# Half of one inverse's chunks finished on ScalarE and GpSimd, and an output turned by quarter-array products

## The diff under test

Layer 1: even chunks are finished as before. For odd chunks the mixing weights are without the identity (kept in `dw`, made in the normalisation), ScalarE writes relu(sum + bias) to one of four buffers, and GpSimd adds that to x. Statistics of a chunk are taken three chunks later. Layer 3: each 128 x 128 transpose becomes four f32 products of a 64 x 64 piece of x (as weights) with a 64 x 64 identity, one in each quarter of the array; the two halves of the rows go to two banks, so both banks serve one unit, each turn waits for the copy before it, and one copy gathers from both banks.

```diff
--- before.py
+++ after.py
@@ -431,6 +431,8 @@
                                           None, ALU.mult))
                 if layer == 1:
                     eng.scalar_tensor_tensor(wcs[:, 0:P], wc[:, :], nscale[:, 0:1], ident[:, :], ALU.mult, ALU.add)
+                    eng.tensor_scalar(dw[:, 0:P], wc[:, :], nscale[:, 0:1], None, ALU.mult)
+                    eng.tensor_scalar(dw[:, P:2 * P], wc[:, :], nscale[:, 1:2], None, ALU.mult)
                     ch.link(eng.scalar_tensor_tensor(wcs[:, P:2 * P], wc[:, :], nscale[:, 1:2], ident[:, :],
                                                      ALU.mult, ALU.add))
                 else:
@@ -1088,7 +1090,17 @@
 
             UNITS = CHUNKS if layer == 3 else 0
             UNIT_LAG = 4
-            psum_read = added if layer == 1 else gelu_done
+            rectified, pool_added = S("rectified"), S("added_by_pool")
+
+            def plain(n):
+                return layer == 1 and n % 2 == 1
+
+            def psum_read(n):
+
+                if layer == 3:
+                    return gelu_done, n + 1
+                return (rectified if plain(n) else added), n // 2 + 1
+
 
             def columns(n):
                 e, m = divmod(n, CPI)
@@ -1162,18 +1174,26 @@
                     def _(eng):
                         eng.memset(w2s[:, :], 0.0).then_inc(S("taps_cleared"), 1)
                         eng.wait_ge(S("taps_cleared"), 1)
+                        for n in range(1, CHUNKS, 2):
+                            eng.wait_ge(rectified, n // 2 + 1)
+                            act = ACTT[n // 2 % 4].rearrange("p (h j) -> p h j", j=2)
+                            eng.tensor_tensor(columns(n), columns(n), act, ALU.add).then_inc(pool_added, 1)
 
                 @block.tensor
                 def _(eng):
                     def turn_out(v):
                         e, group, half = unit(v)
                         eng.wait_ge(added, (v // 2 + 1) * 2)
-                        if v >= 2:
-                            eng.wait_ge(out_copied, v - 1)
+                        if v:
+                            eng.wait_ge(out_copied, v)
                         x = X[:, e * HW:(e + 1) * HW].rearrange("p (h j) -> p j h", j=J)
                         for jj in range(4):
-                            last = eng.transpose(PS[:, TURN_BANK + v % 2, jj * P:(jj + 1) * P],
-                                                 x[:, group * 4 + jj, half * P:(half + 1) * P], ident[:, :])
+                            for k, hh in ((0, 0), (1, 1), (0, 1), (1, 0)):
+                                at = half * P + hh * HALF
+                                last = eng.matmul(PS[OF_X[hh], TURN_BANK + k, jj * HALF:(jj + 1) * HALF],
+                                                  x[OF_X[k], group * 4 + jj, at:at + HALF],
+                                                  ident[OF_X[k], k * HALF:(k + 1) * HALF],
+                                                  start=True, stop=True)
                         last.then_inc(out_turned, 1)
 
                     def make_waves(ws, part):
@@ -1200,10 +1220,11 @@
                     def add_x(n):
 
                         if n >= NBANK:
-                            eng.wait_ge(psum_read, n - NBANK + 1)
+                            eng.wait_ge(*psum_read(n - NBANK))
                         at = n // CPI * P
+                        weights = dw if plain(n) else wcs
                         for k in range(2):
-                            last = eng.matmul(bank(n)[OF_X[k]], wcs[OF_X[k], at + k * HALF:at + (k + 1) * HALF],
+                            last = eng.matmul(bank(n)[OF_X[k]], weights[OF_X[k], at + k * HALF:at + (k + 1) * HALF],
                                               columns(n)[OF_X[k]], start=True, stop=False)
                         last.then_inc(x_mixed, 1)
 
@@ -1246,13 +1267,21 @@
                         eng.wait_ge(out_turned, v + 1)
                         if v >= OUTS:
                             eng.wait_ge(sent[v % OUTS], v // OUTS * 16)
-                        copy(OUT_T[v % OUTS], PS[:, TURN_BANK + v % 2, :]).then_inc(out_copied, 1)
+                        copy(OUT_T[v % OUTS].rearrange("p (j k c) -> p k j c", j=4, k=2),
+                             PS[:, TURN_BANK:TURN_BANK + 2, 0:4 * HALF].rearrange("p k (j c) -> p k j c", j=4))\
+                            .then_inc(out_copied, 1)
 
                     for g in (0, 1):
                         deal(copy, g)
                     for w in range(WAVES):
                         wave_out(eng, copy, 0, w)
                     for n in range(CHUNKS):
+                        if plain(n):
+                            eng.wait_ge(summed, n + 1)
+                            if n >= 8:
+                                eng.wait_ge(pool_added, n // 2 - 3)
+                            eng.activation(ACTT[n // 2 % 4], PS[:, n % NBANK, :], ACT.Relu,
+                                           bias=cbias[:, n // CPI:n // CPI + 1]).then_inc(rectified, 1)
                         if layer == 3:
                             eng.wait_ge(summed, n + 1)
                             if n >= 4:
@@ -1283,7 +1312,7 @@
                                .then_inc(added, 1)
 
                     def measure(n):
-                        eng.wait_ge(added, n + 1)
+                        eng.wait_ge(pool_added if plain(n) else added, n // 2 + 1)
                         eng.bn_stats(stats[:, n * 6:n * 6 + 6], columns(n))
 
                     for g in (2, 3):
@@ -1292,9 +1321,10 @@
                         wave_out(eng, eng.tensor_copy, 1, w)
                     for n in range(CHUNKS + LAG if layer == 3 else CHUNKS):
                         if layer == 1:
-                            finish(n)
-                            if n:
-                                measure(n - 1)
+                            if not plain(n):
+                                finish(n)
+                            if n >= LAG:
+                                measure(n - LAG)
                             continue
                         if n >= LAG:
                             finish(n - LAG)
@@ -1302,7 +1332,8 @@
                         if w:
                             wave_out(eng, eng.tensor_copy, 1, w)
                     if layer == 1:
-                        measure(CHUNKS - 1)
+                        for n in range(CHUNKS - LAG, CHUNKS):
+                            measure(n)
```

## What the kernel has to compute

```python
x = x + L0(_gn(x))    # spline activation, per channel
x = x + L1(_gn(x))    # relu(low-mode DCT/DFT filter + x @ W.T + b)
x = x + L2(_gn(x))    # row scan: relu(conv_row(row + carry) + b)
x = x + L3(_gn(x))    # gelu(low-mode FFT filter + x @ w + b)
```

```python
return jax.nn.relu(v_out + w)                 # L1, w = x @ W.T + b
return jax.nn.gelu(x_filt + x_conv)           # L3
```

## Baseline

| what | value |
|---|---|
| time, median of 3 | 1124.74 us (1124.53 to 1125.42) |
| profiled execution: its time, its span | 1124.61 us, 1122.8 us |
| granted TensorE clock, by core | 0.980 to 0.985 |
| busy: TensorE, VectorE, ScalarE, GpSimd | 1059.0, 824.1, 735.0, 374.4 us |
| first inverse, 546 to 632 us: busy TensorE, VectorE, ScalarE, GpSimd | 83.28, 83.20, 29.67, 0.00 us |
| 1000 to 1122 us (third layer's inverse): the same | 119.30, 53.87, 89.28, 0.00 us |

### Profiler output for the unedited kernel

One profiled execution on the slowest core, in us unless ns is written; L12 is line 12 of the kernel. 1 busy time (PEld: TensorE's weight loads), 2 busy tenths in 40 slices (PEclk: granted clock), 3 DMA queues, 4 the chain that ended last, 5 costly groups with the idle time before them and its releaser, 6 DMA issues. The chain is left out here.

```text
span 1122.8 us, 23671 instructions; the slowest of 8 cores (1116.7 to 1122.8 us)
## 1 busy us (share of the span) xinstructions
PE 1059.0 (94%) x9798; PEld 528.2 (47%) x9798; DVE 824.1 (73%) x1527; ACT 735.0 (65%) x835; POOL 374.4 (33%) x520
## 2 busy tenths in 40 slices
PE   4699999999999999979899899999999998899998
PEld 3333233222222224756566355555555554566665
DVE  5889999999999998965699745555555556544443
ACT  4499999999999997541443144555455542367776
POOL 6244455465766650000000044444444444000000
PEclk9999999999999999999999999999999998799999
DMA  8998888778887862015000020000000000013334
GB/s 240 242 233 209 215 216 222 175 182 189 187 194 177 195 156 75 1 45 184 8 2 2 10 79 1 1 1 1 1 1 1 1 2 1 2 54 127 123 137 165
DMA packets 48795, 113.91 MB, mean 101 GB/s; under 512 B 13952, under 2 KB 14464, under 8 KB 47408
## 3 DMA queue, kind: packets, MB, share of 16 engines
q1 hardware_dynamic: 35568, 78.24, 24.6%
q0 software_dynamic: 13120, 34.16, 13.0%
HBM read 28.47 MB, written 16.78 MB: 40 GB/s over the span
## 5 line engine op out<-in xcount | busy, mean ns | idle before, releaser
L677 ACT ACTIVATE arena<-arena,spline_knots 128x2048 f32<-128x2048 f32 x192 | 366.8, 1993 | 11.5 <-DVE arena L604 11.3
L710 PE MATMUL ps<-arena,w_taps 128*32 128x512 f32 x3072 | 357.5, 600 | 9.7 <-ACT arena L677 7.6
L534 POOL DMA_DIRECT2D arena<-images x256 | 214.4, 845 | 180.1 <-DVE arena L604 148.2
L604 DVE TENSOR_SCALAR arena<-arena,spline_knots 128x2048 f32<-128x2048 f32 x192 | 255.9, 1337 | 21.8 <-PE ps L710 12.0
L1489 POOL TENSOR_TENSOR images<-images,arena 64x256 f32<-64x256 f32 (+1 forms) x192 | 133.6, 696 | 277.8 <-ACT arena L1462 267.7
L710 PEld LDWEIGHTS ps<-arena,w_taps 128*32 128x32 f32 x3072 | 88.7, 109 | 258.1 <-issue 177.2
L1550 PE MATMUL ps<-arena,w_taps 128*128 128x130 f32 (+1 forms) x1024 | 182.4, 301 | 2.3
L1430 DVE SCALAR_TENSOR_TENSOR arena<-ps,small,arena 128x128 f32<-128x128 f32 (+1 forms) x256 | 90.2, 352 | 128.0 <-PE ps L1550 127.4
L1550 PEld LDWEIGHTS ps<-arena,w_taps 128*128 128x128 f32 x1024 | 133.4, 190 | 99.4 <-DVE arena L1430 99.4
L1462 ACT ACTIVATE arena<-ps,small 128x520 f32<-128x520 f32 x64 | 44.5, 695 | 153.4 <-DVE arena L1430 149.9
L1206 PE MATMUL ps<-images,wc_scaled 64*64 64x512 f32 x512 | 132.2, 619 | 3.9 <-DVE images L1282 2.0
(11 more groups left out here) (194 smaller groups left out, 1029.0 us busy)
## 6 DMA issues: line engine op xcount, KB each, us to landing
arena<-images SPq DMA_DIRECT2D x256, 128.0 KB, 4.6
arena<-images POOLq DMA_DIRECT2D x256, 128.0 KB, 4.7
images<-in_x SPq DMA_DIRECT2D x64, 256.0 KB, 6.4
out<-arena SPq DMA_DIRECT2D x64, 256.0 KB, 2.0
arena<-in_r_pack SPq DMA_DIRECT2D x8, 1024.0 KB, 6.8
arena<-in_k_pack SPq DMA_DIRECT2D x2, 1024.0 KB, 6.7
w_taps<-in_w SPq DMA_DIRECT2D x40, 4.0 KB, 1.7
w_forward<-in_c_dw POOLq DMA_DIRECT2D x1, 128.0 KB, 2.9
```

The lines of the kernel that those rows point to most:

```text
L534: eng.dma_start(PAIR[k % 2][lane * C:(lane + 1) * C, q * 2 * SC:(q + 1) * 2 * SC], X[q * C:(q + 1) * C, k * 2 * SC:(k + 1) * 2 * SC])\
L604: eng.tensor_scalar(SQ[n % 4].rearrange("p (q n) -> p q n", q=Q), u, ktab[:, at + d:at + d + 1], ktab[:, at + 3 + d:at + 4 + d], ALU.max, ...
L677: eng.activation(SQ[n % 4], SQ[n % 4], ACT.Square, bias=ktab[:, at + 6 + d:at + 7 + d]).then_inc(squared, 1)
L710: last = eng.matmul(PS[q * C:(q + 1) * C, i % 3 * 2 + part, :], diag[:, at:at + C], SQ[n % 4][:, q * SC:(q + 1) * SC], start=(d == 0), sto ...
```

## A guess before measuring

TensorE was taken to set the pace in the third layer and, after the change, in the first inverse. Sum: 1124.7 + 23 (turns) + 6 (first inverse) = 1154 us, less some 5 for overlap: 1149 us, 80% range 1113 to 1166.

## Measured

Slower: a run takes 5.7% more time than it did.

The change made the kernel slower: 1189.92 us (median, 1186.39 to 1197.57) against 1125.08 us before in the same comparison, a ratio of 1.0568 (95% interval 1.0497 to 1.0638). The profiled execution has a span of 1184.5 us, 61.7 us more than before. The stages between the two changed ones keep their length: from the first inverse's last aggregation of statistics to the first turned unit there are 364.7 us before (632.9 to 997.6) and 366.6 us after (658.2 to 1024.8). The loss lies in the two stages that the change touches.

The account below looks back on a forecast made before the run.

Parts of the forecast that it names:

- Two amounts that were taken off: First inverse: perhaps 10 us gained by relieving VectorE; third layer: some 5 us for overlap where turns meet the mixing.
- VectorE leads the first inverse and the change relieves it by 10 us, less 2 for a longer tail: First inverse: VectorE's 82.8 us loses 32 finishes, TensorE then leads at 79 us at most; perhaps 10 us gained, tail 2.
- ScalarE's copies behind rectified chunks hold TensorE up, 4.5 us at each of three segment ends, 14 us: First inverse, segment ends: wave copies queue behind rectifications, ending 6.5 us after chunk 13; TensorE wants them after about 2.
- A turn costs what the wave tables' products cost, 1.14 us: Third layer: 16 quarter products priced like the waves' products, each turn 0.78 to 1.14 us, 23 us more over 64.
- The 5 us that were taken off for overlap of turns and mixing: Third layer: some 5 us subtracted from the 1154 us sum for overlap where turns meet the mixing.
- The copy before has time: Third layer: each turn waits for the previous unit's copy, which has time at a step of 2.16 us; no cost added.
- The other side: Third layer: turns of 0.43 us, ScalarE holds the step near 1.6 us, about 12 us back, 1115 us; faster had 0.27.

## Afterwards

### Why the prediction was wrong

The prediction said slower, 1149 us with a range of 1113 to 1166; the kernel takes 1190, some 65 us more than before where about 24 were forecast: 6 in the first inverse and 18 in the third layer. The profiled executions show 26 for the first inverse, from its first mixing product to its last aggregation of statistics (90.5 to 116.5 us), and 34 for the third layer, from its first turn to its last (121.8 to 156.0). The direction held, and so did the two mechanisms that were named. What failed is the price of TensorE's waits in the first inverse, where half of the waits and the clock were missing, and the wait for the copy of the unit before, which was put at nothing. Two amounts that were taken off came out too large as well.

**The main cause, in two halves.** With the first inverse's change alone the kernel took 1156.14 us against 1124.85 before, with the third layer's change alone 1158.43 us. The first half comes from ScalarE's wave copies, which the change puts behind rectified chunks: when the same kernel copied them at chunks 2 and 3 of each eight and not at 5 and 7, it took 1121.27 us. The second half comes from turning the output by plain f32 products in quarters: a turn grew from 0.78 us (four transposes) to 1.18 us (32 instructions), which over 64 turns is 26 of the 34 us; the wait for the copy of the unit before makes the other 8.

**VectorE leads the first inverse and the change relieves it by 10 us, less 2 for a longer tail: right mechanism, too large a gain.** Before, 64 finishes were spread over 82.8 us. With the wave copies early, TensorE leads and this stage takes 85.2 us against 90.5: 5.3 us less, not 8. GpSimd adding beside VectorE cost VectorE little. A finish takes 770 ns in the mean before, 776 after the change and 802 with the copies early, where the engines stand still less; a chunk's statistics take 678, 683 and 696 ns. That is at most some 2 us in all for 32 finishes and 64 statistics.

**ScalarE's copies behind rectified chunks hold TensorE up, 4.5 us at each of three segment ends, 14 us: right mechanism, wrong count, and a missing term.** This is the step that failed first. The trace shows six waits, five of 3.9 us and one of 3.3, 22.7 us in all. The three at segment ends are 11.0 us, somewhat less than forecast; the three in the middle of segments, 11.7 us, were not in the sum. The prediction looked only at the end of a segment, where the mixing needs the new waves. But each pair of wave tables also shares its PSUM banks with the pair before, so TensorE stops in the middle of a segment too, before it makes the next pair. That bank wait stood in the code, and in `make_waves` it is the first line.

**The clock was not in the sum at all.** Behind each wait of 3.9 us TensorE's products ran at 1.2 GHz and not 2.4: half a chunk's products start 0.85 to 0.92 us apart where they had started 0.44 us apart. Over the stage the granted clock fell from 0.98 or more to between 0.81 and 0.90, by core. The stage is 31.3 us longer than with the copies early (116.5 against 85.2); the waits are 22.7 of that, so about 9 us are left for the half clock. The starts of the products behind the six waits, compared with the same products at full clock, add up to about 9 us too. On the slowest core of the kernel with the first inverse's change alone, at a clock of 0.81 and with the same six waits, the stage took 122.4 us, so some 14 us are left there. The Trainium skill (TensorE: Matmul & The Clock Gate, "HAM oscillation — how this bites in real kernels") describes the same pattern for a loop that waits for a DMA before each burst of products: each burst starts at the lower clock. The trace agrees for waits on ScalarE's copies, and with the waits gone the clock is 1.00.

**A turn costs what the wave tables' products cost, 1.14 us: right.** It was 1.18 us, so 64 turns cost 26 us where 23 were forecast. The wave products of the trace before had the same columns, the same number of instructions and as many tiles (four, of 32 rows and not 64), and carried the price over. The 5 us that were taken off for overlap of turns and mixing did not come: 64 x 0.40 us and the waits below, 8 us, make up the 34. Leaving half of the products out halved the turn to 0.59 us, so the price is one of rounds: about 0.29 us for a round of four products. The Trainium skill (TensorEngine Tiling (Array Packing), "Restrictions" under the tile-to-partition mapping) says that tiling by columns rules out the transpose mode for f32 input. No run here tried a transpose in a quarter; the traces show one instruction for each of four whole transposes and two for each of 16 quarter products. Written as plain products on the whole array the turn took 1.95 us and the kernel 1199.16 us, so the quarters save 0.8 us of what the plain product loses, and the transpose saves more.

**"The copy before has time": wrong by 8 us.** This is the other step that failed: the prediction put the wait of each turn for the copy of the unit before at nothing. With whole-array transposes and only this wait added the kernel took 1131.46 us against 1124.85, and its 64 turns 129.8 us against 121.8. In the kernel after the change, turns waited ten times for such a copy, 8.2 us in all. For an average chunk the copy does have time. But where ScalarE has a wave copy between its own copies, and at the end, where nothing stands between two turns, the copy is late; six of the ten waits are of the first kind and four of the second. ScalarE's timeline after the change shows the first case, a unit's copy and a wave copy merged in one line:

```profile
1065.47 2.49 ACT L1264 ACTIVATE arena<-ps 128x512 f32<-128x512 f32 x2 [0.57 <-PE ps L1193]
1067.99 0.69 ACT L1289 ACTIVATE arena<-ps,small 128x512 f32<-128x512 f32 x1
1068.57 0.59 ACT L1264 ACTIVATE arena<-ps 128x512 f32<-128x512 f32 x1
```

The next turn starts at 1069.31 us, having waited 0.83.

**The other side, 1115 us if quarter products stream at their moving columns, 0.43 us a turn: it did not come.** They do not stream so: a turn took 1.18 us. And even with half of its products left out, when the turn took 0.59 us, the kernel took 1125.43 us, no gain, with 123.6 us from the first to the last turn against 121.8. Ten waits for the copy of the unit before are 8.6 us of what was lost again; the rest I have not taken apart.

### What to carry to other kernels

Before work is put on an engine that already serves copies, follow its queue in program order: a copy that used to run ahead now waits for every sum in front of it, and every buffer that it empties, PSUM banks too, is a place where TensorE can stop; where to put the copy was worth 35 us here (1156 to 1121 us). Price a new product from the row of the kernel's own product with the same columns, tiles and type, not from its moving columns.

### What the runs showed of the hardware

A wait of 3.9 us on TensorE cost more than itself: 22.7 us of waits came with about 9 us lost to products at half clock, and on the slowest core of the kernel with the first inverse's change alone with about 14.

The small products of the wave tables (32 instructions with 64 moving columns each) hardly felt the lower clock. In the kernel with the first inverse's change alone one such group took 1.17 us (626.08 to 627.25) with mixing products at 1.2 GHz on both sides of it, 0.85 us for half a chunk; at full clock it took 1.14 us and the mixing products 0.44.

A plain f32 product with the identity, 128 weight columns and 128 moving columns on the whole array, took 0.49 us in a row of four (1.95 us), two instructions of 0.24 us; a whole transpose, one instruction, took 0.20 us. The eight weight loads of the plain products filled 1.83 us, 0.23 us each. One instruction's 128 moving columns take 0.11 us by the mixing products (512 columns in 0.44 us). The Trainium skill (TensorE: Matmul & The Clock Gate, "LDWEIGHTS (loading the stationary operand)") gives a load as about the columns divided by 1.2 GHz, 0.11 us for 128 columns. One such load and one such stream of columns, one behind the other, would be 0.22 us, an estimate with that page's figure, near the measured 0.24; a load that is itself slower would fit as well. No run tells the two apart, and whether the stride of 256 bytes between the weight columns matters was not tried.
